# Masked relu attention over item histories: GpSimd picks each row's block of the copied sums, and one matmul turns the 64 columns left

**Profiler page.** How to read it: one execution, slowest core, us unless ns; L and a number is a source line. 1 busy time by engine, 2 the same in 40 slices (tenths; PEclk the granted TensorE clock), 3 DMA queues, 4 the chain that set the end, 5 groups by cost and what they waited for, 6 DMA issues and landing times.

```text
span 275.7 us, 9556 instructions
## 1 busy us (share of the span) xinstructions
PE 236.0 (86%) x4176; PEld 130.0 (47%) x4176; DVE 245.1 (89%) x198; ACT 75.6 (27%) x190; POOL 3.8 (1%) x7
## 2 busy tenths in 40 slices
PE   2455978989899998989899898989899898989994
PEld 1011535554364545544464545545464545545573
DVE  0589879999999999999999999999999999999930
ACT  4013404214051503315050502305050411405130
POOL 5000000000000000000000000000000000000000
PEclk9999799999999999999999999999999999999997
DMA  7999999999999999999999999999999999999102
GB/s 219 416 434 429 420 424 430 417 424 427 417 423 431 420 423 431 425 420 429 427 423 433 422 423 433 423 421 431 422 425 433 418 422 425 428 419 426 75 2 78
DMA packets 11392, 108.00 MB, mean 392 GB/s; under 512 B 1392, under 2 KB 2800, under 8 KB 3312
## 3 DMA queue, kind: packets, MB, share of 16 engines
q1 hardware_dynamic: 11088, 107.22, 92.7%
q10 hardware_dynamic: 288, 0.54, 0.7%
HBM read 107.23 MB, written 0.52 MB: 391 GB/s over the span
## 4 chain that ended last, share of the span: by engine, by line
DMA 50%; issue 25%; DVE 16%; PE 5%; SPq 2%; DVEq 1%; ACT 0%
DMA hist<-history 50%; DVE turned L265 12%; DVE turned_rest L274 3%; PE ps_c L366 2%; DVE masked L287 1%; PE ps_turn L420 1%; SPq L103 1%; DVE att L293 1%; PE ps_m L356 1%; PE ps_out L430 0%; DVE outs L303 0%; SPq L116 0%; DVEq L333 0%; DVEq L93 0%; PE ps_turn L422 0%
## 5 line engine op out<-in xcount | busy, mean ns | idle before, releaser
L265 DVE STREAM_TRANSPOSE turned<-hist 128x3072 f32<-128x3072 f32 x62 | 208.4, 3361 | 9.7 <-DMA hist<-history 6.1
L356 PE MATMUL ps_score<-hist,g_cols 128*32 128x400 f32 x992 | 98.1, 514 | 31.0 <-DMA hist<-history 29.3
L366 PE MATMUL ps_c<-turned,w_all 128*32 128x256 f32 x1536 | 92.0, 380 | 0.4 <-ACT w_all L182 0.4
L366 PEld LDWEIGHTS ps_c<-turned,w_all 128*32 128x32 f32 x1536 | 48.6, 110 | 38.8 <-issue 13.4
L356 PEld LDWEIGHTS ps_score<-hist,g_cols 128*32 128x32 f32 x992 | 26.5, 110 | 73.1 <-issue 40.6
L198 ACT COPY sums<-ps_c 128x320 f32<-128x320 f32 x32 | 13.6, 425 | 125.3 <-PE ps_c L382 125.3
L182 ACT COPY w_all<-ps_at 32x448 f32<-32x448 f32 x60 | 31.4, 523 | 46.6 <-PE ps_at L395 46.1
L420 PE MATMUL ps_turn<-const,sums 128*64 128x16 f32 x256 | 17.7, 210 | 0.0
L274 DVE STREAM_TRANSPOSE turned_rest<-hist 128x128 f32<-128x128 f32 x64 | 17.2, 269 | 0.0
L420 PEld LDWEIGHTS ps_turn<-const,sums 128*64 128x64 f32 x256 | 16.1, 138 | 1.5
L395 PEld LDWEIGHTS ps_at<-const,att 128*32 128x32 f32 x720 | 13.1, 114 | 6.4 <-issue 4.5
(11 more groups left out here) (44 smaller groups left out, 54.2 us busy)
## 6 DMA issues: line engine op xcount, KB each, us to landing
hist<-history SPq DMA_DIRECT2D x63, 1600.0 KB, 11.5
hist<-history SPq DMA_DIRECT2D x2, 800.0 KB, 7.2
msk<-mask SPq DMA_DIRECT2D x8, 200.0 KB, 10.6
out<-outs SPq DMA_DIRECT2D x1, 480.0 KB, 3.7
tgt_t<-target_t ACTq DMA_DIRECT2D x1, 448.0 KB, 4.4
w_s<-weights SPq DMA_DIRECT2D x1, 128.0 KB, 2.5
const<-consts ACTq DMA_DIRECT2D x1, 81.0 KB, 2.7
tgt_t<-target_t SPq DMA_DIRECT2D x1, 64.0 KB, 3.8
```

The source lines that it names most:

```text
L265: nc.vector.transpose(turned[:, p * STEPS + s].rearrange("p n j c -> p n (j c)"), hist[:, s].rearrange("p t r l -> p (t r) l")[:, :, 0:MAI ...
L356: op = nc.tensor.matmul(ps[t * COLS:(t + 1) * COLS, 0:2 * L], g_cols[:, p, t, s, q, :], hist[:, s, t, 2 * q:2 * q + 2].rearrange("p i l -> ...
L366: nc.tensor.matmul(ps_c[u][t * COLS:(t + 1) * COLS, 0:CU], w_all[:, j, t, u].rearrange("p g r -> p (g r)"), turned[:, slots, t * PAIRS:(t ...
```

**Starting point.**

| | before |
|---|---|
| median of 3 runs | 276.35 us (276.1 to 276.79) |
| the profiled execution | 277.47 us, span 275.7 us |
| granted TensorE clock, mean of the span | 0.989 |
| busy: TensorE, its weight loads | 236.0 us (86%), 130.0 us (47%) |
| busy: VectorE | 245.1 us (89%) |
| busy: ScalarE | 75.6 us (27%) |
| busy: GpSimd | 3.8 us (1%) |
| moved from and to HBM | 391 GB/s over the span |

**Task.**

```python
# target_item (2048, 64), history_sequence (2048, 200, 64), mask (2048, 1, 200), all float32 but the int32 mask
Q = target_item @ W_q
K = jnp.einsum('bld,da->bla', history_sequence, W_k)
V = jnp.einsum('bld,da->bla', history_sequence, W_v)
scores = jnp.einsum('ba,bla->bl', Q, K) / SCALE
scores = scores * mask[:, 0, :].astype(scores.dtype)
attention = jax.nn.relu(scores)
out = jnp.einsum('bl,bla->ba', attention, V)
out = out @ W_o + target_item
```

**Patch.** ScalarE copies the sums as before. GpSimd then multiplies all 640 elements of a row by a 0/1 mask from two new groups of columns in the constants (one of 8 blocks, one of 2 blocks), and adds the ten blocks of 64 columns in four additions (320, 128, 64 and 64 elements), the last of them into `picked`. TensorE turns `picked` with one matmul against the identity. Each operation is chained to the next by a semaphore; ScalarE's copy of the next sums waits for the pick, where it waited for the turn. The very last window keeps the old turn. In the last window's list for TensorE, an output product and the second half of the last weights are placed earlier.

```diff
--- before.py
+++ after.py
@@ -28,7 +28,7 @@
 FIRST = 2 * HALF
 REMAIN = (B // 2 - FIRST) // 2
 
-C_ID, C_OWN, C_SEL, C_END = 0, 128, 160, 162
+C_ID, C_OWN, C_SEL, C_PICK, C_END = 0, 128, 160, 162, 172
 
 
 def attention_kernel(nc, target_t, history, mask, weights, consts, out):
@@ -57,6 +57,7 @@
 
         w_all = sb("w_all", [P, JS + 1, TILES, 2, GROUPS, 8])
         sums = sb("sums", [P, SU // SQ, 2, SQ])
+        picked = sb("picked", [P, 2 * SQ])
         csum_t = sb("csum_t", [2 * SQ, P])
         w_s = sb("w_s", [A, 4, D])
         m_score = sb("m_score", [P, 2, D])
@@ -85,6 +86,8 @@
         turned_done, rest_done = sem("turned_done"), sem("rest_done")
         at_done, w_placed = sem("at_done"), sem("w_placed")
         ctx_done, sums_read = sem("ctx_done"), sem("sums_read")
+        own_done, halved, quartered, paired, rested, picked_done = (sem(n) for n in (
+            "own_done", "halved", "quartered", "paired", "rested", "picked_done"))
         csum_done, csum_read = sem("csum_done"), sem("csum_read")
         product_done, out_ready = sem("product_done"), sem("out_ready")
 
@@ -152,6 +155,30 @@
             nc.gpsimd.memset(m_out[:], 0.0).then_inc(zeroed, 1)
             nc.gpsimd.memset(w_all[:], 0.0).then_inc(zeroed, 1)
 
+            def pick_sums(w):
+
+                pool.wait_ge(sums_read, 2 * w + 2)
+                keep = const[:, C_PICK:C_PICK + 10].rearrange("p (k o) -> p k o", o=1).broadcast_to([P, 10, 2 * SQ])
+                flat = sums[:].rearrange("p k u c -> p k (u c)")
+                nc.gpsimd.tensor_tensor(flat, flat, keep, ALU.mult).then_inc(own_done, 1)
+                pool.wait_ge(own_done, w + 1)
+                flat = sums[:].rearrange("p k u c -> p (k u c)")
+                n = 2 * SQ
+                nc.gpsimd.tensor_tensor(flat[:, 0:5 * n], flat[:, 0:5 * n], flat[:, 5 * n:10 * n], ALU.add).then_inc(halved, 1)
+                pool.wait_ge(halved, w + 1)
+                nc.gpsimd.tensor_tensor(flat[:, 0:2 * n], flat[:, 0:2 * n], flat[:, 2 * n:4 * n], ALU.add).then_inc(quartered, 1)
+                pool.wait_ge(quartered, w + 1)
+                nc.gpsimd.tensor_tensor(flat[:, 0:n], flat[:, 0:n], flat[:, n:2 * n], ALU.add).then_inc(paired, 1)
+                pool.wait_ge(paired, w + 1)
+
+                ge(pool, csum_done, w)
+                nc.gpsimd.tensor_tensor(picked[:], flat[:, 0:n], flat[:, 4 * n:5 * n], ALU.add).then_inc(picked_done, 1)
+
+            pool.wait_ge(const_loaded, 16)
+            pick_sums(0)
+            with pool.Fori(1, WINDOWS - 1) as w:
+                pick_sums(w)
+
         @block.scalar
         def _(act):
             def place_g(w, p):
@@ -194,7 +221,7 @@
             def read_sums(w, u):
                 act.wait_ge(ctx_done, 2 * w + u + 1)
 
-                ge(act, csum_done, w)
+                ge(act, picked_done, w)
                 nc.scalar.copy(sums[:, :, u, :], ps_c[u][:, 0:SU].rearrange("p (k c) -> p k c", c=SQ)).then_inc(sums_read, 1)
 
             def read_csum(w):
@@ -411,6 +438,11 @@
 
             own = ident.rearrange("p (m r) -> p m r", r=8)
 
+            def turn_picked(w):
+                pe.wait_ge(picked_done, w + 1)
+                ge(pe, csum_read, w)
+                nc.tensor.matmul(ps_turn[0:2 * SQ, 0:P], picked[:], ident, start=True, stop=True).then_inc(csum_done, 1)
+
             def turn_sums(w):
 
                 pe.wait_ge(sums_read, 2 * w + 2)
@@ -437,7 +469,7 @@
                 score(w, p, 0)
                 turn_weights(w - 1)
                 if past2:
-                    turn_sums(w - 2)
+                    turn_picked(w - 2)
                 score(w, p, 1)
                 sum_first(w - 1, 1 - p, 0)
                 sum_second(w - 1, 1 - p, 0)
@@ -486,20 +518,20 @@
             last = WINDOWS - 1
             score(last, 1, 0, True)
             turn_weights(last - 1)
-            turn_sums(last - 2)
+            turn_picked(last - 2)
             score(last, 1, 1, True)
             sum_first(last - 1, 0, 0)
             sum_second(last - 1, 0, 0)
+            product(last - 2)
             score(last, 1, 2, True)
             turn_last_weights(0)
-            product(last - 2)
             sum_first(last - 1, 0, 1)
             score(last, 1, 3, True)
             sum_second(last - 1, 0, 1)
+            turn_last_weights(1)
             sum_first(last, 1, 0, WINDOWS)
-            turn_last_weights(1)
             sum_second(last, 1, 0)
-            turn_sums(last - 1)
+            turn_picked(last - 1)
             sum_first(last, 1, 1, WINDOWS + 1)
             sum_second(last, 1, 1)
             product(last - 1)
@@ -515,6 +547,8 @@
     n = np.arange(SQ)
     c[:, C_OWN:C_OWN + SQ] = p[:, None] % PAIRS == n // REST
     c[p, C_SEL + p % 2] = 1
+    c[p, C_PICK + p % 8] = 1
+    c[p, C_PICK + 8 + p % 8 // PAIRS] = 1
     return c
```

**After the run.** The edit cost 1.8% of the run time.

The change made the kernel slower: 281.43 us (279.89 to 282.86, 4 runs) against 276.57 us before, a ratio of 1.0176 with a 95% interval of 1.0119 to 1.0233. The forecast was no change at 276.6 us, with a range that ended at 280.5. The ratios in this document leave out one slow run, the 283.76 us of the experiment that puts the old turn's matmuls back; its median includes it.

A forecast was written before the change was run, and what follows sets the result against it. The prediction took the stream of history tiles (DMA share 1.00 at 425 GB/s) to bound the kernel; 276.35 - 0.45 (half the end's gain) + 0.7 (VectorE waiting for GpSimd) gave about 276.6 us, no change, range 275.3 to 280.5.

The forecast's parts named there:

- The stream bounds the windows, so that TensorE's saving buys nothing there: In each steady window: history-tile DMA is the bound (share 1.00), so TensorE's saving of about 1.3 us gains nothing.
- The pick takes 2 to 4 us: GpSimd's five operations per window: about 2 us at VectorE's masking-row prices, 4 us at twice that.
- If they wait for GpSimd (chance 0.45): VectorE's two both-inputs-in-SBUF operations, each window: lag 1 to 2 us, about 1 us reaching the end, 277.0 to 277.5 us.
- 0.6 us behind: In the window: VectorE's pair with both inputs in SBUF starts at 137.39, 0.6 us into the pick begun at 136.79.
- At the end, 0 to 0.9 us to be gained: After the last copy: turn 0.4 instead of 1.3 us; gains 0.9 if pick under 2.65 us, nothing at 3.55; half expected.
- The rival put at 290 us: Strongest way to end slower: each of 14 windows loses 1 us of VectorE beyond its slack, 290 us; no own chance.

**Why the prediction was wrong.**

**The main cause.** The change made the kernel slower, 281.43 us against 276.57, because in each window two small VectorE operations wait for GpSimd. GpSimd's pick (its five operations on the copied sums) reads SBUF just when VectorE makes the attention weights, with two operations that read both inputs from SBUF: one took 0.86 us in the mean instead of 0.37, the other 0.43 instead of 0.19. That is 12.5 us over the 17 times that they run, on an engine whose transposes had waited 9.7 us in the whole span, some 0.4 us in each steady window of 15.6 us (3.5 us in the nine windows from 100 to 246 us). With the pick started only behind these two operations, all else of the change kept but the place of TensorE's turn, the kernel took 276.32 us, 0.9975 times the kernel before (0.9957 to 0.9993). With memsets of the same length in the pick's place, in the kernel before, it took 277.01 us (0.9998, 0.9978 to 1.0018), with both operations at their old length: it is the reading that meets, not the activity. Nor is it the clock: in the changed kernel's trace three of the windows ran in part at the lower granted clock (0.89 in the mean), but with one line of TensorE's last window put back all 13 windows had a clock of 1.00 and took 15.87 us in the mean, against 15.62 before.

**The stream bounds the windows, so that TensorE's saving buys nothing there: right for the kernel before.** With the pick left out, TensorE's shorter turn left a window at 15.65 us (15.62 before), so the windows gave nothing; that kernel took 275.15 us, 0.994 times (0.9917 to 0.9962), and its end was 1.2 us shorter in the trace. The gain was larger than the 0.9 us forecast for it: the medians of that comparison differ by 276.83 - 275.15 = 1.7 us.

**The pick takes 2 to 4 us: right.** The five operations take 1.26 + 0.86 + 0.46 + 0.32 + 0.32 = 3.22 us, 3.5 with the gaps between them, and TensorE waited for them for 1.3 us in the whole span. The new turn takes 0.43 us, as estimated.

**"If they wait for GpSimd (chance 0.45), VectorE falls behind by 1 to 2 us, the tiles queued ahead keep the stream fed, and about 1 us of the lag reaches the end": this is the step that failed.** That they might wait was seen; what a wait costs was not. The forecast's sum gave it 0.7 us, for one lag over the whole run. The lag doesn't end, because the pick follows VectorE: TensorE waits for the weights that the two operations make (20.1 us in 14 waits, none before), and the pick starts when TensorE has gone through its list from there. In the timeline of the changed kernel the weights are ready at 124.43, the pick starts 13.05 us later and the next weights' operation 14.46 us later; in the next window the weights are ready at 140.27, and the same two come 13.06 and 14.83 us later. Both distances start from one event, so the next window meets the pick again and pays again: the weights' operation came 1.4 to 1.8 us behind the pick's start in 10 of the 14 windows and 0.1 to 1.0 us behind it in the others, where the forecast had put it 0.6 us behind. Windows became 0.36 us longer (15.98 us against 15.62), 4.7 us over 13 of them.

**The price is not in proportion to the wait.** The kernel before with GpSimd's five operations added took 277.76 us, only 1.0029 times (1.0002 to 1.0055): the two operations waited 0.59 us in the mean, and a window was only 0.09 us longer than before. After the change they wait 0.73 us in the mean, and a window is 0.36 us longer. What counts in the traces is how much later VectorE gets on to its next large transpose, as part of a wait falls into time in which it stood there anyway. In the mean of ten windows (4 to 13), from the start of the first of the two operations:

| kernel | to the next large transpose (us) | a window (us) |
|---|---|---|
| before | 0.78 | 15.61 |
| before, with GpSimd's five operations | 1.08 | 15.62 |
| the change, with the old turn's matmuls put back | 1.14 | 15.68 |
| the change, with one line of the end put back | 1.33 | 15.88 |
| the change | 1.39 | 15.94 |

The first 0.30 us cost nothing, as the rest of VectorE's window, which had held waits, got shorter by as much (15.61 - 0.78 = 14.83 us before, 15.62 - 1.08 = 14.54 with GpSimd's operations added). From there on that rest stays at 14.54 or 14.55 us, so what goes beyond is paid in full in each window. In the traces the shorter turn on TensorE is what moves the pick earlier: with the old turn's matmuls put back beside the pick, the first of the two operations was down to 0.45 us and a steady window to 15.68 us. That kernel's time, 280.65 us (1.0156, 1.0087 to 1.0226), was no proof of a saving, as its first windows and its end were longer. So TensorE's new list without the pick gave -0.6%, GpSimd's operations without that list +0.3%, and together they give +1.8%; that the shift of the pick makes the difference is shown for the length of a window and stays open for the time.

**At the end, 0 to 0.9 us to be gained: missed too.** The end got 0.6 us longer instead. The last weights' two operations took 1.19 + 0.73 us instead of 0.37 + 0.19, and TensorE stood 2.86 us for them, as the change had put the turn of these weights ahead of 1.5 us of sums that could have been done meanwhile. With that one line put back the kernel took 279.88 us (1.0135, 1.009 to 1.018) and its end 25.5 us instead of 26.6; in that trace the last pick also came too late to be met, so how much of it the order alone gives isn't settled.

**The rival put at 290 us had the right form.** It let every window lose VectorE's wait beyond its slack; that is what happened, with 0.36 us a window in the place of 1.

The Trainium skill, "SBUF — State Buffer", section "Who interferes with whom", says that a VectorE instruction with two SBUF inputs contends with a GpSimd instruction that reads SBUF, not with one that only writes, and that the ports they share are an exclusive lock. The runs agree: 0.86 against 0.37 us beside reads, 0.37 beside memsets, and the operation with one input in PSUM stayed at 0.53 us beside reads. In the timeline a VectorE operation that began 0.07 us behind a GpSimd addition of 0.86 us ended 0.23 us behind it.

**What to carry to other kernels.**

Before work is moved to GpSimd, look in the timeline for VectorE operations with both inputs in SBUF at the moment at which the new work will run, and for VectorE's idle time in a window: here a delay of 0.30 us a window lay within it and was nearly free (0.3% in all), and what went beyond it was paid in every window. A lag doesn't pass where what causes it follows: where the new work starts from a chain that waits for the delayed engine, the two meet again in each round. Starting the work behind the event that it collides with (here a wait on one more semaphore, and its consumer placed later) can cost nothing: 0.9975 times the kernel before.

**What the runs showed of the hardware that was not expected.**

Two engines on the same SBUF reads hold each other up in both directions: where VectorE's operation went first, GpSimd's addition took 1.00 us instead of 0.86. And a wait shows up as busy time: the records of the first operation grew to 1.02 us, with no more idle time ahead of them than before (0.6 us in all), so that neither the list of waits nor the idle columns named GpSimd; only the operation's mean, 863 ns against 367, and the timeline gave it away.
